# Cross-attention opening: no filler and no spreading products ahead of the query products, weights by halves, folds in one run

### What is the reference?

```python
x = x + cross_attention(layernorm(x), ctx, ctx)      # x (32, 32, 256), ctx (32, 257, 256), 16 heads of 64
x = x + linear_attention(layernorm(x))               # causal, 16 heads of 16
x = x + moe(layernorm(x))                            # 8 experts, top 2, plus a shared one

def cross_attention(queries, keys, values):          # the part that the change touches
    q = (queries @ Wq.T + bq)                        # heads of 64
    k = (keys @ Wk.T + bk)
    v = (values @ Wv.T + bv)
    att = softmax(q @ k.T / sqrt(64))
    return (att @ v) @ Wo.T + bo
```

### Which lines change?

The filler products at the start are gone. The last context rows are no longer loaded once and spread by TensorE and ScalarE, but spread by four DMA loads (one row to 128 partitions each). The query weights are loaded in two halves of the contraction, and the 16 query products run over the first half for all heads and then over the second, each head pair in a bank of its own. The first context tile is loaded ahead of the second half of the key weights, and the fourth transposed context tile ahead of the third context tile. The four folds run back to back; the key bias products stand between the score tiles of batch 0, all four of which now come ahead of the first transpose of probabilities. VectorE's and ScalarE's orders follow from that, and VectorE makes the key bias term in two operations in place of three. The diff, whole:

```diff
--- before.py
+++ after.py
@@ -54,15 +54,13 @@
 PIECES = 3
 BKD = 130
 
-SCORES_IN = ((0, 0), (0, 1), (1, 0), (0, 2), (0, 3), (1, 1), (1, 2), (1, 3))
-
 
 HIGH_AT = ((), ((0, 0),), ((0, 1), (0, 2)), ((1, 0), (1, 1)))
 HIGH_AFTER = {1: ((5, 1), (5, 2)), 2: ((6, 0), (6, 1)), 3: ((6, 2), (7, 0)), 4: ((7, 1), (7, 2)),
               5: ((8, 0), (8, 1)), 6: ((8, 2), (9, 0)), 7: ((9, 1), (9, 2))}
 
 
-WARM = {"start": 4, "norm": 8, "features": 7, "mask": 1, "halves": 1, "divide": 3, "copy": 2, "center": 4}
+WARM = {"start": 0, "norm": 8, "features": 7, "mask": 1, "halves": 1, "divide": 3, "copy": 2, "center": 4}
 
 QX_BY = {"vector": ((0, 4), (4, 8)), "scalar": ((7, 8), (2, 4)), "pool": ((4, 7), (0, 2))}
 
@@ -148,13 +146,12 @@
         of_head = sb("of_head", [P, LH // KC])
         zero = sb("zero", [P, 1])
         eps_sb = sb("eps_sb", [P, 1])
-        sel4 = sb("sel4", [NB, NB, P])
+        ones_row = sb("ones_row", [1, P])
         bq_sb = sb("bq_sb", [P, HP])
         bk_sb = sb("bk_sb", [P, HP])
         bkd = sb("bkd", [P, 2 * BKD])
         bv_sb = sb("bv_sb", [P, HP])
         bo_row = sb("bo_row", [1, D])
-        last_rows = sb("last_rows", [NB, D])
         gate = sb("gate", [P, KC, E])
         gate_h = sb("gate_h", [P, KC, E], F32R)
         gate_l = sb("gate_l", [P, KC, E], F32R)
@@ -173,7 +170,6 @@
         lnt = sb("lnt", [P, 3, 4])
 
         qb_heads = sb("qb_heads", [P, P])
-        qb = sb("qb", [P, NB, QT])
         qbs = sb("qbs", [P, NB, QT])
         qb_left = sb("qb_left", [P, NB, QT])
         mx = sb("mx", [P, NB, QT])
@@ -246,10 +242,9 @@
         fw_h = [at(slot_at[s] + FW * 4, f"fw_h{s}", [P, FW], F32R) for s in range(SLOTS)]
 
         ps = ctx.enter_context(nc.psum_tensor("ps", [P, 8, 512], F32))
-        LAST_BANK = (4, 5)
-        Q_BANK = (1, 2)
+        Q_BANK = (4, 0)
         FOLD_BANK = (((4, 5), (6, 7)), ((1, 2), (3, 0)))
-        QB_BANK = 0
+        QB_BANK = 7
         S_BANK = 4
         PT_BANK, U_BANK = (1, 2), (3, 0)
         ATT_BANK = ((4, 5), (6, 7))
@@ -262,7 +257,8 @@
             return ap.bitcast(F32)
 
 
-        ld = {n: sem(f"{n}_loaded") for n in ("x", "last", "wq", "bq", "bk", "bv", "bo", "gate", "wv", "wo", "lw")}
+        ld = {n: sem(f"{n}_loaded") for n in ("x", "bq", "bk", "bv", "bo", "gate", "wv", "wo", "lw")}
+        wq_ld = [sem(f"query_weights_loaded{kc}") for kc in range(KC)]
         wk_ld = [sem(f"key_weights_loaded{i}") for i in range(2)]
         ct_ld = [sem(f"context_transposed_loaded{b}") for b in range(NB)]
         cn_ld = [sem(f"context_loaded{b}") for b in range(NB)]
@@ -272,8 +268,6 @@
         ct_split = sem("context_transposed_split")
         cn_split = sem("context_split")
         c_last_ready = sem("last_keys_copied")
-        last_made = sem("last_rows_spread")
-        last_copied = sem("spread_last_rows_copied")
         gate_ready = sem("router_weights_split")
         masks = sem("masks_steps")
         bkd_ready = sem("key_bias_ready")
@@ -357,28 +351,24 @@
         def made_fold(g, dt, odd):
             return ps[:, FOLD_BANK[g][dt][odd], :].rearrange("p (h b q) -> p h b q", h=4, q=T)
 
-        def made(b, t):
-
-            return SCORES_IN.index((b, t)) + 1 if b < 2 else QT * b + t + 1
-
         def biases(b, t):
 
-            return t + 1 if b == 0 else QT + 2 * (b - 1) + t // 2 + 1
+            return max(t, 1) if b == 0 else QT + 2 * (b - 1) + t // 2
 
         block = ctx.enter_context(nc.Block())
 
-        IDENT, SELECT, EPS_READY, PADS, ALL_MASKS = 2, 4, 6, 9, 14
+        IDENT, EPS_READY, PADS, ALL_MASKS = 2, 5, 8, 13
 
 
         @block.sync
         def _(sp):
             sp.dma_start(x[:], a["x"]).then_inc(ld["x"], 16)
-            sp.dma_start(wq[:], a["wqT"]).then_inc(ld["wq"], 16)
-            sp.dma_start(bq_sb[:], a["bq"]).then_inc(ld["bq"], 16)
-            for i in range(2):
+            for kc in range(KC):
+                sp.dma_start(wq[:, kc], a["wqT"][:, kc]).then_inc(wq_ld[kc], 16)
+
+            def load_wk(i):
                 w = slice(4 * i, 4 * i + 4)
                 sp.dma_start(wk[:, w], a["wk"][:, w]).then_inc(wk_ld[i], 16)
-            sp.dma_start(bk_sb[:], a["bk"]).then_inc(ld["bk"], 16)
 
             def load_ct(b):
                 sp.dma_start(ct[:, b], a["ctxT"][b]).then_inc(ct_ld[b], 16)
@@ -387,14 +377,24 @@
                 sp.dma_start(cn[:, b], a["ctx"][b, 0:KT * P, :].rearrange("(k p) d -> p k d", p=P)
                              ).then_inc(cn_ld[b], 16)
 
+            def spread_last(b):
+                sp.dma_start(cn_last[:, b], a["ctx"][b, NK - 1].partition_broadcast(P)).then_inc(cn_ld[b], 16)
+
+            load_wk(0)
             load_ct(0)
+            load_wk(1)
+            sp.dma_start(bk_sb[:], a["bk"]).then_inc(ld["bk"], 16)
             load_ct(1)
             load_cn(0)
+            spread_last(0)
             load_ct(2)
             load_cn(1)
+            spread_last(1)
+            load_ct(3)
             load_cn(2)
-            load_ct(3)
+            spread_last(2)
             load_cn(3)
+            spread_last(3)
             sp.dma_start(fw_raw[0][:], a["ffn"][:, 0:FW]).then_inc(fw_ld[0], 16)
             sp.dma_start(wv[:], a["wvT"]).then_inc(ld["wv"], 16)
             sp.dma_start(bv_sb[:], a["bv"]).then_inc(ld["bv"], 16)
@@ -434,9 +434,7 @@
             st.link(nc.gpsimd.memset(ident[:], 0.0))
             st.link(nc.gpsimd.affine_select(out=ident[:], in_=ident[:], compare_op=ALU.not_equal, fill=1.0,
                                             base=0, pattern=[[-1, P]], channel_multiplier=1))
-            st.link(nc.gpsimd.memset(sel4[:], 0.0))
-            st.link(nc.gpsimd.affine_select(out=sel4[:], in_=sel4[:], compare_op=ALU.not_equal, fill=1.0,
-                                            base=0, pattern=[[-1, NB], [0, P]], channel_multiplier=1))
+            st.link(nc.gpsimd.memset(ones_row[:], 1.0))
             st.link(nc.gpsimd.memset(zero[:], 0.0))
             st.link(nc.gpsimd.memset(eps_sb[:], LN_EPS))
             st.link(nc.gpsimd.memset(bkd[:], 0.0))
@@ -476,7 +474,7 @@
                 split(ct_h[s][:], ct_l[s][:], ct[:, b], ct_split, 2 * (b - 1))
 
             def split_cn(b):
-                pool.wait_ge(cn_ld[b], 16)
+                pool.wait_ge(cn_ld[b], 32)
 
                 nc.gpsimd.tensor_tensor(cn[:, b], cn[:, b], cn_last[:, b, None, :].broadcast_to([P, KT, D]),
                                         ALU.subtract).then_inc(cn_split, 1)
@@ -497,12 +495,11 @@
 
             keep_last(0)
             split_ct(1)
-            pool.wait_ge(last_copied, 2)
             split_cn(0)
             split_ct(2)
             split_cn(1)
+            split_ct(3)
             split_cn(2)
-            split_ct(3)
             split_cn(3)
             pool.wait_ge(ld["gate"], 16)
             split(gate_h[:], gate_l[:], gate[:], gate_ready, 0)
@@ -537,7 +534,7 @@
                 nc.scalar.activation(lnt[:, n, 0:1], ln_v[:, n:n + 1], ACT.Exp, scale=-0.5).then_inc(ln_y, 1)
 
 
-            act.dma_start(last_rows[:], a["ctx"][:, NK - 1, :]).then_inc(ld["last"], 16)
+            act.dma_start(bq_sb[:], a["bq"]).then_inc(ld["bq"], 16)
             nc.scalar.preload_act_table_set("natural_log_exp_and_others")
             act.wait_ge(masks, EPS_READY)
 
@@ -548,10 +545,6 @@
 
             guess(0)
             copy_rowsT(0)
-            for i in range(2):
-                act.wait_ge(last_made, i + 1)
-                copy(cn_last[:, 2 * i:2 * i + 2, :], ps[:, LAST_BANK[i], :].rearrange("p (b d) -> p b d", d=D)
-                     ).then_inc(last_copied, 1)
 
             def fold_copies(g, dt):
 
@@ -583,11 +576,8 @@
             fold_copies(0, 0)
             fold_copies(0, 1)
             fold_copies(1, 0)
-            exp(0, 0)
-            exp(0, 1)
             fold_copies(1, 1)
-            exp(0, 2)
-            exp(0, 3)
+            exps(0)
             for b in range(NB):
                 for k in range(KT):
 
@@ -741,7 +731,7 @@
             dve.wait_ge(ld["bq"], 16)
             for i in range(2):
                 dve.wait_ge(q_made, i + 1)
-                V.tensor_tensor(q[:, 4 * i:4 * i + 4, :], bank3(Q_BANK[i], 4),
+                V.tensor_tensor(q[:, 4 * i:4 * i + 4, :], ps[:, Q_BANK[i]:Q_BANK[i] + 4, 0:P],
                                 bq_sb[:, 4 * i:4 * i + 4, None].broadcast_to([P, 4, P]), ALU.add
                                 ).then_inc(q_ready, 1)
 
@@ -753,11 +743,10 @@
             def query_bias():
 
                 dve.wait_ge(qb_made, 2)
-                V.tensor_copy(qb[:], ps[:, QB_BANK, P:P + NB * QT].rearrange("p (b t) -> p b t", t=QT)
-                              ).then_inc(qb_ready, 1)
+                made = ps[:, QB_BANK, P:P + NB * QT].rearrange("p (b t) -> p b t", t=QT)
+                st.link(V.tensor_scalar(qbs[:], made, SCALE, None, ALU.mult))
+                V.scalar_tensor_tensor(qb_left[:], made, -SCALE, qbs[:], ALU.mult, ALU.add).then_inc(qb_ready, 1)
```

(140 more changed lines are left out.)

### Where does the old version spend its time?

The page is one execution under the profiler, slowest core; times in us unless marked ns, Lnnn a source line. Parts: engine busy times, 40 slices in busy tenths (PEclk is TensorE's granted clock), DMA queues, the critical chain, the costliest instruction groups (busy, mean ns, idle before and its releaser), DMA issues.

```text
span 116.2 us, 2431 instructions; the slowest of 8 cores (114.5 to 116.2 us)
## 1 busy us (share of the span) xinstructions
PE 104.9 (90%) x938; PEld 92.8 (80%) x938; DVE 58.7 (50%) x163; ACT 62.4 (54%) x141; POOL 78.3 (67%) x76
## 2 busy tenths in 40 slices
PE   0998999968789999999999796999999999999990
PEld 0867998856667989888788683878989999999980
DVE  0601227867696877961114487457973444223431
ACT  4104009453364769897921299472738687664520
POOL 6500169999006979398999038999705999999800
PEclk9999999999999999999999999999999999999999
DMA  2999999999994000730199999930000850000001
GB/s 61 144 252 248 340 280 255 331 340 266 353 350 175 16 3 3 254 158 0 51 289 263 327 282 301 378 152 0 6 0 0 292 205 0 6 0 0 0 0 48
DMA packets 4853, 18.66 MB, mean 161 GB/s; under 512 B 997, under 2 KB 2282, under 8 KB 3178
## 3 DMA queue, kind: packets, MB, share of 16 engines
q1 hardware_dynamic: 4834, 18.51, 51.1%
q10 hardware_dynamic: 8, 0.00, 0.0%
HBM read 18.38 MB, written 0.13 MB: 159 GB/s over the span
## 4 chain that ended last, share of the span: by engine, by line
PE 70%; DVE 22%; issue 2%; ACT 2%; POOL 1%; POOLq 0%
PE ps L957 6%; PE ps L990 6%; PE ps L959 5%; PE ps L958 5%; PE ps L1238 4%; PE ps L1243 4%; PE ps L1237 4%; PE ps L1037 4%; PE ps L1077 4%; PE ps L965 3%; PE ps L978 3%; PE ps L1148 3%; DVE pr L786 3%; PE ps L1253 3%; PE ps L1091 3%; PE ps L1009 3%
## 5 line engine op out<-in xcount | busy, mean ns | idle before, releaser
L495 POOL TENSOR_TENSOR fw_l<-fw_raw,fw_h 128x768 fp32r<-128x768 f32 (+2 forms) x30 | 50.1, 1704 | 7.5 <-ACT fw_h L524 7.5
L524 ACT ACTIVATE fw_h<-fw_raw 128x768 fp32r<-128x768 f32 (+2 forms) x30 | 21.9, 791 | 0.0
L1237 PE MATMUL ps<-fw_h,x_h 128*128 128x384 f32 (+1 forms) x38 | 13.4, 354 | 0.2 <-ACT x_h L524 0.2
L931 DVE TENSOR_TENSOR hT_l<-ps,hT_h 128x384 fp32r<-128x384 f32 (+1 forms) x10 | 5.3, 530 | 16.3 <-ACT hT_h L524 16.2
L1238 PE MATMUL ps<-fw_l,x_h 128*128 128x384 f32 (+1 forms) x38 | 12.7, 335 | 0.0
L965 PE MATMUL ps<-ident 128*128 128x128 f32 x60 | 9.2, 301 | 2.9 <-POOL sel L438 2.9
L965 PEld LDWEIGHTS ps<-ident 128*128 128x128 f32 x60 | 8.5, 211 | 3.6 <-POOL sel L438 2.9
L566 ACT ACTIVATE ps<-ps,mx 128x257 f32<-128x257 f32 x16 | 7.1, 445 | 7.3 <-DVE mx L777 4.5
L667 ACT ACTIVATE sg<-ps,lnt 128x384 f32<-128x384 f32 (+1 forms) x10 | 5.4, 554 | 8.0 <-PE ps L1243 6.2
L1243 PE MATMUL ps<-fw_h,x_l 128*128 128x384 f32 (+1 forms) x38 | 9.7, 337 | 0.0
L461 POOL TENSOR_TENSOR cn_h<-cn,zero 128x512 fp32r<-128x512 f32 x4 | 4.2, 1038 | 7.5 <-PE ps L959 7.3
(11 more groups left out here) (154 smaller groups left out, 252.0 us busy)
## 6 DMA issues: line engine op xcount, KB each, us to landing
fw_raw<-in_ffn SPq DMA_DIRECT2D x9, 1152.0 KB, 12.7
ct<-in_ctxT SPq DMA_DIRECT2D x4, 258.0 KB, 10.5
wq<-in_wqT SPq DMA_DIRECT2D x1, 1024.0 KB, 8.1
wk<-in_wk SPq DMA_DIRECT2D x2, 512.0 KB, 10.0
cn<-in_ctx SPq DMA_DIRECT2D x4, 256.0 KB, 10.8
wv<-in_wvT SPq DMA_DIRECT2D x1, 1024.0 KB, 15.9
wo<-in_woT SPq DMA_DIRECT2D x1, 1024.0 KB, 19.7
lw<-in_lwT SPq DMA_DIRECT2D x1, 1024.0 KB, 22.2
```

What stands on the lines that cost most here:

```text
L495: nc.gpsimd.tensor_tensor(fw_l[s][:, w], fw_raw[s][:, w], f32(fw_h[s][:, w]), ALU.subtract).then_inc(fw_low, 1)
L524: return nc.scalar.activation(dst, src, ACT.Identity)
L1237: mm(dst, x3_h[:, kc, :], weights(fw_h, kc), start=kc == 0, stop=False)
```

### How fast was the old version?

| what | value |
|---|---|
| time, median of 3 (lowest to highest) | 117.78 us (117.73 to 118.27) |
| the profiled execution's own time | 117.9 us |
| its span on the slowest core (core 2) | 116.2 us |
| spans of the eight cores | 114.5 to 116.2 us |
| busy PE / PEld / DVE / ACT / POOL | 104.9 / 92.8 / 58.7 / 62.4 / 78.3 us |
| chain that ended last | PE 70%, DVE 22%, issue 2%, ACT 2%, POOL 1% |
| granted TensorE clock | 1.000 (all 40 slices 9) |
| DMA | 18.66 MB, mean 161 GB/s |
| from issue to landing, medians | x 2.4, wq 8.1, wk 10.0, transposed context 10.5, context 10.8 us |

### What did the forecast say?

The prediction took a mostly TensorE chain to bound the kernel, with the change at its head. It summed 117.8 - 2.9 - 1.0 = 113.9 us, said 114.2 for returning waits, range 112.7 to 116.6.

### Faster or slower?

Change in run time: -3.2%.

The changed kernel takes 0.968 of the time before (95% interval 0.9635 to 0.9733): 114.13 and 114.12 us against 117.62 to 118.27.

The account below looks back on a forecast made before the run.

Parts of the forecast that it names:

- The sum: Whole kernel: 117.8 - 2.9 - 1.0 = 113.9 us, put at 114.2 because some of the gain may return as waits.
- the opening: From the start to the folds: folds start at about 13.3 us, some 2.9 us earlier.
- the order behind it: From the folds to 36.41 us, 20.2 us before: new order of bias, scores and transposes gives about 1 us less.
- The spreading products leave the path: Head of the chain: transposes start at about 5.4 us, not 8.64; query products at about 6.6, 3.1 us earlier.
- The query weights are there by 6.6 us: Before the query products: first half of the weights landed by 6.6 us, second by about 9.5; one piece took 8.1.
- The rate of the products: Query products: 32 instructions beginning cold cost about the same as with filler, 6.7 us in all against 6.41.
- Behind the folds, about 1 us: From the folds to 36.41 us: bias beside first scores, one VectorE copy fewer, batch 0's scores before its transposes; 1 us less.
- Behind that TensorE is full and shifts as a whole: After 36.41 us: TensorE runs without a gap, so the rest only moves earlier; no further gain counted.
- The way to slower: Load queue, folds and scores: 0.5 MB of spreading loads delays splits, TensorE stays slow; ends at 118.6 us; slower 0.07.

### Why was the prediction right in the sum and wrong in its split?

**The sum.** The forecast was 114.2 us with a range of 112.7 to 116.6; the changed kernel measured 0.968 of 117.75, 114.0 us. That the number fits is in good part luck, as two errors of about equal size and opposite sign cancel in it: 2.9 and 1.0 us were forecast for the opening and the order behind it, and with each alone the kernel became 1.3% (0.5 to 2.1%, about 1.5 us) and 2.5% (1.9 to 3.1%, about 2.9 us) faster. The main cause of the measured gain is thus the order of folds, key bias and scores: from the start of the folds to the last transpose of batch 1's probabilities the slowest core takes 18.27 us after 20.74, and 1.97 of these 2.47 us are time in which TensorE stood idle. The opening is the smaller part.

**The spreading products leave the path: right.** The forecast had the transposes at about 5.4 us. They start at 5.75 on the slowest core and at 5.25 on the earliest, after 8.64 before.

**The query weights are there by 6.6 us: this step failed.** One load of 1 MB had needed 8.1 us, and I expected its first half 5.4 us after its issue at 1.2, without a row that shows a load of that size in the opening. On the slowest core it took 7.11 us from issue, and the products began at 8.48 with TensorE idle for 2.07 us before them. Three of the eight cores began at 6.8 or earlier, about as forecast, but the time is that of the slowest. With the query weights of the changed kernel put back into one load it took 0.85 us more (114.89 against 114.04 us), so the halves do help, by much less than the proportion of bytes. That the old opening hid this is plain in its table of cores: seven of its cores began at 9.76 or 9.77 because the spreading products held them, and only one at 9.87 because of the weights. Taking away the work uncovered the load behind it.

**The rate of the products: right.** Forecast 6.7 us for the 32 instructions beginning cold, 6.65 measured on the slowest core, against 6.41 on the slowest core of the kernel before, with filler. With only the four fillers put back the products took 5.18 to 6.61 us over the cores, and without them 5.06 to 6.75. So beginning without that filler costs nothing that these runs show. From one and the same start at 9.76 the cores of the kernel before took 4.95 to 6.41 us: in the microsecond from 12.8, core 3 has 12 of the instructions in flight and core 2 has 7, so the moment at which TensorE turns quick differs from core to core. It differs from run to run too: on core 7 of the changed kernel the products took 5.32 us in one execution and 6.42 in another. The Trainium skill, "TensorE: Matmul & The Clock Gate", Part 1, "What's actually happening", says that the number of cold matmuls varies from run to run for the same kernel; these two executions agree.

**Behind the folds, about 1 us: right in kind, mis-sized.** The walk through the waits gave about 1 us for the new order. It was 2.47 us, from 20.74 to 18.27; with the new order on the old opening the stretch took 18.27 again, and with the new opening and the old order 20.58. Two things were left out of that walk. First, the four folds, issued in one run, show less busy time than in three runs: 2.06 + 1.16 + 1.16 = 4.38 us for 32, 16 and 16 instructions, 3.84 for 64. That is 0.54 us, about the 0.50 of busy time saved in the stretch; as the ends of matmuls are modelled in the profile, part of it may be the tail that each run is given. Secondly, TensorE's idle time in the stretch fell by 1.97 us. Before, it stood idle for 1.03 and for 0.96 us until VectorE had normalized probabilities of batch 0, with two of that batch's four score tiles behind the first of these waits, and for 0.68 us in three shorter waits. Now all four score tiles come ahead of the first transpose, and one wait of 0.57 us is left; from 27.38 us on TensorE carries the chain. I had counted VectorE's saved operations, and not how long TensorE stood idle for VectorE. The operations are the small part: VectorE's scaling of the key bias took 0.84 us before and 0.17 now, but with the new opening and the old order it took 0.61 us beside the chain, and the stretch was no shorter for it. How much each part of the new order gives (the folds in one run, the key bias between the scores, all scores ahead of the transposes) was not measured one by one.

**Behind that TensorE is full and shifts as a whole: right.** From the last transpose of batch 1's probabilities to the end the slowest core took 79.15 us before and 78.68 after.

**The way to slower, the spreading loads delaying GpSimd's splits and TensorE staying slow through the folds and scores: it did not come.** The four spreading loads of 0.5 MB are in the trace (19.18 MB after 18.66), GpSimd's first split starts at 16.53 us after 15.61, and no wait of TensorE in the stretch behind the folds names them: its idle time there is 0.70 us in all. TensorE ran the folds at the old rate or better (3.84 us for all four).

### What carries over to other kernels?

When work is taken from in front of a wait, ask which load was hidden behind it, and ask that of the latest core, not of the mean. Where the engines take turns in a stretch, count whose idle time the new order removes before counting the operations it saves: here the order was worth twice the opening, 2.9 us against 1.5. And look for the next load before repairing a cold start. With ten filler products around the transposes of the changed kernel, the query products took 3.74 us on core 1, but its folds began at 12.14 us, after 12.25 without, as it now waited 1.66 us for key weights. On the latest core the folds did begin sooner, at 13.61 after 15.05; the two executions of that kernel, 112.75 and 114.07 us, don't tell it from the changed one.

### What did the runs show of the hardware?

- The 32 instructions of the query products took 3.74 us on a core that had run filler nearly without a gap from 1.59 us, and 6.65 us on one that had not: 0.117 and 0.208 us each, a ratio of 1.8, near that of TensorE's two levels of 2.4 and 1.2 GHz. The granted clock in these stretches reads 1.00 in both. The Trainium skill, "TensorE: Matmul & The Clock Gate", Part 1, "Seeing it yourself", says that on trn2 the profiler's events of the clock gate have been seen to be unreliable; the duration of instructions decides here.
- In the kernel before TensorE was busy nearly all the time from 2.93 us on, and yet its products ran slow at first (4.95 to 6.41 us). What filled most of that time were products with operands of 4 rows (`4*128 4x256`, 3.78 us); with ten fillers of 128 rows in the changed kernel the products were quick from their first on five cores (3.74 to 4.07 us in all). Whether it is the rows or the amount that makes the difference was not tried.
- Eight cores that issue the same load at the same point of the program, each 1.2 us after its own start, get it at different times: the first 512 KB of the query weights landed from 4.2 to 7.1 us after issue over the cores of one execution, on each core behind the same 128 KB of x.
- In the kernel before, VectorE's scaling of the key bias (128x16, read from and written to SBUF) took 0.17 us on core 3 and 0.25 to 1.26 us on the other cores. Where it was long, it ended within 0.04 us of the GpSimd operation that ran beside it: on core 0 it ran from 20.15 to 21.40 and GpSimd's from 20.10 to 21.37; on core 2 they ended at 21.74 and 21.71. In the changed kernel the same operation reads PSUM and took 0.17 us on all eight cores. That GpSimd holds it up is what these ends suggest; no run took GpSimd's work away.
